# LayerNorm, attention and a routed FFN on one core: the normalisation of x moves from GpSimd to ScalarE, and three engines get new orders

**Profile.** The page is one execution under the profiler, slowest core; times in us unless marked ns, Lnnn a source line. Parts: engine busy times, 40 slices in busy tenths (PEclk is TensorE's granted clock), DMA queues, the critical chain, the costliest instruction groups (busy, mean ns, idle before and its releaser), DMA issues. The chain is left out here.

```text
span 674.0 us, 23267 instructions
## 1 busy us (share of the span) xinstructions
PE 567.5 (84%) x8972; PEld 323.5 (48%) x8972; DVE 506.5 (75%) x1001; ACT 416.7 (62%) x546; POOL 465.7 (69%) x797
## 2 busy tenths in 40 slices
PE   2377897998989798898979889897998999889985
PEld 1253453644546364454636445463644546454533
DVE  4499678787868878687877868787786877877722
ACT  1232577666657766665776666676656676767582
POOL 4673768677877767787676778777667867665364
PEclk9995799998989989898999989998988999999998
DMA  5453333453544445344534545453542544453221
GB/s 123 110 141 105 108 87 103 119 153 101 148 121 127 120 128 150 96 142 120 138 117 126 149 102 145 120 146 101 135 135 75 140 126 134 115 144 104 81 56 48
DMA packets 91094, 79.84 MB, mean 118 GB/s; under 512 B 27230, under 2 KB 74846, under 8 KB 90974
## 3 DMA queue, kind: packets, MB, share of 16 engines
q1 hardware_dynamic: 82834, 69.50, 38.2%
q10 hardware_dynamic: 8152, 8.85, 3.9%
HBM read 52.40 MB, written 25.13 MB: 115 GB/s over the span
## 5 line engine op out<-in xcount | busy, mean ns | idle before, releaser
L652 ACT ACTIVATE probs<-ring_ps 128x1024 f32<-128x1024 f32 x288 | 285.8, 1026 | 147.6 <-PE ring_ps L807 142.4
L1098 DVE TENSOR_REDUCE block_max<-ring_ps 128x16 f32<-128x1024 f32 x288 | 339.9, 1214 | 31.7 <-PE ring_ps L846 30.9
L495 POOL TENSOR_SCALAR_AFFINE_SELECT probs<-probs 64x256 f32<-64x256 f32 x512 | 202.9, 413 | 42.1 <-ACT probs L652 15.8
L871 PE MATMUL pv_ps<-probs,v_pad 128*32 128x512 f32 (+7 forms) x2048 | 163.5, 427 | 25.9 <-POOL probs L495 25.1
L807 PE MATMUL ring_ps<-q_stack,k_stack 51*64 51x512 bf16 (+7 forms) x2048 | 119.0, 297 | 28.0 <-DVE block_max L1098 25.3
L846 PE MATMUL ring_ps<-k_stack,q_stack 48*64 48x512 bf16 (+7 forms) x2048 | 120.0, 297 | 0.0
L871 PEld LDWEIGHTS pv_ps<-probs,v_pad 128*32 128x32 f32 x2048 | 51.9, 111 | 103.2 <-issue 58.0
L547 POOL TENSOR_TENSOR rope_b<-rope_a,parts 128x512 f32<-128x512 f32 x31 | 36.0, 1161 | 81.8 <-ACT parts L704 81.8
L807 PEld LDWEIGHTS ring_ps<-q_stack,k_stack 51*64 51x64 bf16 x2048 | 49.4, 108 | 85.3 <-issue 74.4
L837 PE MATMUL ring_ps<-mask 64*64 64x128 bf16 (+1 forms) x1152 | 69.7, 228 | 10.9 <-ACT probs L652 6.9
L672 ACT ACTIVATE hT<-misc_ps,b_sb 128x512 f32<-128x512 f32 x64 | 44.2, 691 | 41.5 <-PE misc_ps L909 41.5
(11 more groups left out here) (78 smaller groups left out, 610.5 us busy)
## 6 DMA issues: line engine op xcount, KB each, us to landing
w_sb<-in_L_ffn_W_dram SPq DMA_DIRECT2D x32, 256.0 KB, 2.9
pv_dram<-pv_sb ACTq DMA_DIRECT2D x30, 256.0 KB
q_parts_dram<-parts SPq DMA_DIRECT2D x64, 96.0 KB, 1.9
k_parts_dram<-parts SPq DMA_DIRECT2D x64, 96.0 KB, 2.0
q_stack<-q_parts_dram SPq DMA_DIRECT2D x64, 96.0 KB
k_stack<-k_parts_dram SPq DMA_DIRECT2D x63, 96.0 KB
x_in<-in_L_attn_x_dram SPq DMA_DIRECT2D x16, 256.0 KB, 4.7
q_stack<-q_parts_dram SPq DMA_DIRECT2D x64, 64.0 KB
```

What stands on the lines that cost most here:

```text
L495: pool.affine_select(out=view, in_=view, compare_op=ALU.is_ge, fill=0.0, base=0, pattern=[[0, view.shape[1]], [1, KB]], channel_multiplier ...
L652: nc.scalar.activation(probs[:, k % 9, :], scores_buf(k)[:, :], ACT.Exp, scale=SCALE)\
L871: last = nc.tensor.matmul(pv_ps[32 * p:32 * p + 32, KB * j:S], v_pad[par][:, j, PH * half + p, :], probs[:, ch, col:col + S - KB * j], sta ...
L1098: nc.vector.tensor_reduce(block_max[:, k // 9, k % 9, :], max_buf(k)[:, :].rearrange("q (a c) -> q a c", c=KB), AX.X, ALU.max).then_inc(bl ...
```

**Starting point.**

| | before |
|---|---|
| median of 3 runs | 675.41 us (672.65 to 678.41) |
| profiled execution, its own time | 675.7 us |
| its span | 674.0 us |
| mean granted TensorE clock | 0.949 |
| TensorE busy | 567.5 us (84%) |
| VectorE busy | 506.5 us (75%) |
| GpSimd busy | 465.7 us (69%) |
| ScalarE busy | 416.7 us (62%) |

**Computes.**

```python
# x: (16, 512, 128); 16 heads of 8; 8 experts, d_ff 512; all float32
def reference(x, w_qkv, w_out, Wr, br, W1, b1, W2, b2):
    xn = (x - mean(x)) / sqrt(var(x) + 1e-5)          # over the 128 features
    q, k, v = split(xn @ w_qkv, 3)                    # to 16 heads
    q, k = rope(q), rope(k)
    scores = where(causal, q @ k.T * 8 ** -0.5, finfo.min)
    attn = (softmax(scores) @ v) @ w_out
    top1 = argmax(mean(xn, axis=1) @ Wr + br)         # one expert for each batch row
    h = relu(xn @ W1[top1] + b1[top1])
    return x + attn + h @ W2[top1] + b2[top1]
```

**Change tried.** The normalisation of x, so far `(x - mean) * rstd` on GpSimd in gap 1, becomes `rstd * x + shift` on ScalarE in gap 4, with `shift = -mean * rstd` formed on VectorE in gap 3. On GpSimd, `last_part(b, 0)` of gap 3 and `rest(b, 1)` of gap 6 now stand behind the mask of their gap. On ScalarE, the copy of `pv` and the first conversion of q go from gap 1 to gap 0, the second conversion of q from gap 3 to gap 2, and the first of k from gap 6 to gap 5. On TensorE, the fifth part of the second half of `pv` goes from gap 1 to gap 0, behind the fourth.

```diff
-              9: (0, 1, 0), 10: (0, 1, 1), 11: (0, 1, 2), 0: (-1, 1, 3), 1: (-1, 1, 4)}
+              9: [(0, 1, 0)], 10: [(0, 1, 1)], 11: [(0, 1, 2)], 0: [(-1, 1, 3), (-1, 1, 4)]}
...
@@ GpSimd @@
                 pool.wait_ge(var_done, at(1, b, off, 0))
+                if later(v := at(TT, b, off - 1, TT - 1)):
+                    pool.wait_ge(xn_done, v)
                 pool.tensor_tensor(rstd[:, :], var_eps[:, :], minus_half[:, :], ALU.pow).then_inc(rstd_done, 1)
-
-            def ln_apply(b, off):
-                pool.wait_ge(rstd_done, at(1, b, off, 0))
-                for t in range(TT):
-                    tokens = x_in[(b + off) % 4][:, t, :]
-                    pool.tensor_scalar(tokens, tokens, mean_var[:, t, 0:1], rstd[:, t:t + 1],
-                                       ALU.subtract, ALU.mult).then_inc(xn_done, 1)
...
-                    if c == 3 and has(2) and b != -1:
-                        last_part(b, 0)
                     if c == 5 and has(2) and b != -1:
                         rotate(b, 1)
-                    if c == 6:
-                        if has(0):
-                            mask_group(b, 0, 4)
-                        if has(2) and b != -1:
-                            rest(b, 1)
+                    if c == 6 and has(0):
+                        mask_group(b, 0, 4)
...
                     if c == 1:
                         if has(2) and b != -1:
                             rest(b, 0)
-                        if has(4):
-                            ln_apply(b, 4)
+                    if c == 3 and has(2) and b != -1:
+                        last_part(b, 0)
+                    if c == 6 and has(2) and b != -1:
+                        rest(b, 1)
...
@@ ScalarE @@
+            def ln_apply(b, off):
+                act.wait_ge(shift_done, at(1, b, off - 3, 0))
+                for t in range(TT):
+                    tokens = x_in[(b + off) % 4][:, t, :]
+                    nc.scalar.activation(tokens, tokens, ACT.Identity, bias=shift[:, t:t + 1],
+                                         scale=rstd[:, t:t + 1]).then_inc(xn_done, 1)
...
-                    if c == 1:
+                    if c == 0:
+                        if has(2) and b != -1:
+                            part(b, 0, 0)
                         if has(-1):
                             copy_pv(b, -1, 1)
-                        if has(1) and b != -1:
-                            relu(b, 1, 1 - par, 2)
                         if has(-1) and b != B:
                             write_pv(b, -1, 1)
+                    if c == 1 and has(1) and b != -1:
+                        relu(b, 1, 1 - par, 2)
+                    if c == 2:
+                        if has(1) and b != -1:
+                            relu(b, 1, 1 - par, 3)
                         if has(2) and b != -1:
-                            part(b, 0, 0)
-                    if c == 2 and has(1) and b != -1:
-                        relu(b, 1, 1 - par, 3)
-                    if c == 3 and has(2) and b != -1:
-                        part(b, 0, 1)
+                            part(b, 0, 1)
+                    if c == 4 and has(4):
+                        ln_apply(b, 4)
                     if c == (3 if b == -1 else 5) and has(1):
                         copy_v(b, par)
-                    if c == 6 and has(2) and b != -1:
+                    if c == 5 and has(2) and b != -1:
                         part(b, 1, 0)
...
@@ VectorE @@
+            def ln_shift(b, off):
+                dve.wait_ge(rstd_done, at(1, b, off, 0))
+
+                if later(v := at(TT, b, off - 1, TT - 1)):
+                    dve.wait_ge(xn_done, v)
+                nc.vector.scalar_tensor_tensor(out=shift[:, :], in0=mean_var[:, :, 0], scalar=-1.0, in1=rstd[:, :],
+                                               op0=ALU.mult, op1=ALU.mult).then_inc(shift_done, 1)
...
+                    if c == 3 and has(4):
+                        ln_shift(b, 4)
```

More of the change, by code:

```diff
@@ L114, in layernorm_attention_moe_kernel @@
     PV_PARTS = [[0], [1, 7], [2, 6], [3, 5], [4]]
-    PV_GAP = {3: (0, 0, 0), 4: (0, 0, 1), 5: (0, 0, 2), 6: (0, 0, 3), 7: (0, 0, 4),
-              9: (0, 1, 0), 10: (0, 1, 1), 11: (0, 1, 2), 0: (-1, 1, 3), 1: (-1, 1, 4)}
+    PV_GAP = {3: [(0, 0, 0)], 4: [(0, 0, 1)], 5: [(0, 0, 2)], 6: [(0, 0, 3)], 7: [(0, 0, 4)],
+              9: [(0, 1, 0)], 10: [(0, 1, 1)], 11: [(0, 1, 2)], 0: [(-1, 1, 3), (-1, 1, 4)]}
     ROUTE = 96
@@ L172, in layernorm_attention_moe_kernel @@
         rstd = sb("rstd", [128, TT], fp32)
+        shift = sb("shift", [128, TT], fp32)
         minus_half = sb("minus_half", [128, TT], fp32)
@@ L230, in layernorm_attention_moe_kernel @@
         rstd_done = sem("rstd_done")
+        shift_done = sem("shift_done")
         xn_done = sem("xn_done")
@@ L1060, in step @@
                         fill_gap(c)
-                    if c in PV_GAP and has(PV_GAP[c][0]):
-                        off, half, i = PV_GAP[c]
-                        pv(b, off, par if off == 0 else 1 - par, half, i)
+                    for off, half, i in PV_GAP.get(c, []):
+                        if has(off):
+                            pv(b, off, par if off == 0 else 1 - par, half, i)
                     misc(b, par, c, has)
```

**Effect.** The edit saved 3.4% of the run time.

The changed kernel took 651.81 us (median of 4 runs, 650.35 to 656.39) beside 676.27 us of the kernel before (4 runs): ratio 0.9655, 95% interval 0.959 to 0.972, so 3.5% faster. The profiled execution took 650.35 us, its span is 648.6 us with a mean granted clock of 0.974.

What follows compares the result with a forecast made beforehand. TensorE was taken as the busiest engine, held up by GpSimd's late mask in gap 4. Sum: 675.4 - 25 (mask waits) - 12 (slower matmuls) + 8 (block maxima) = 646 us, range 635 to 661 in 8 of 10 cases.

Steps and rivals of the forecast that it cites:

- The mask waits go: Gap 4, second part of pv's first half: GpSimd's mask ends at about 389, TensorE no longer waits, 25 us go.
- The matmuls behind the pause get faster: TensorE's pv group and first projection matmul behind the pause speed up: 1.0 us a row, 12 us over 13 rows.
- TensorE's waits for block maxima grow: With TensorE busy over 90% and VectorE close behind, these waits may grow: 8 us taken back, a guess.
- The way to the other side: ScalarE holds back exps of gaps 1 and 5; 16 rows each lose 0.6 us net: 685 us; slower by over 1%: 0.03.
- ScalarE's four operations: Normalisation added in gap 4: 0.35 us each, 1.4 us in all, inside 4.71 us in which ScalarE sits idle.

**Why the prediction was right.**

The main cause of the 24.5 us gained (676.27 to 651.81): GpSimd's mask for the second part of pv was ready about 1.95 us after TensorE wanted it, once in each of 12 rows, and the change made it ready in time. Waits for masks fell from 25.1 to 2.1 us. It was shown in both directions. With the four normalising operations on GpSimd ahead of its idle time the kernel took 648.5 us and waited 2.1 us; with the same operations behind that idle time, directly ahead of the mask, and nothing else changed, it took 684.5 us and waited 27.0 us.

The forecast was 646 us: the time before, less two terms, plus a third. Its mechanism, a late mask and slower matmuls behind most of the waits for it, is what the runs show. The size of the third term was luck.

- **The mask waits go, 25 us.** Measured 23.0 us. The 52 operations are 13 groups of four, and I counted 13 rows; the first group runs in a step that has no pv yet, so 12 rows wait. 12 times 1.95 us is 23.4 us. The mask was also as early as forecast: it ended 1.2 us before TensorE wanted it, against 1.1 us by the forecast (389 against 390.1). What set that time was no longer the normalisation, though, but VectorE's share in the last part of the maxima, for which GpSimd waited 4.00 us.
- **The matmuls behind the pause get faster, 12 us.** Measured 11.1 us: 567.5 to 556.4 us of TensorE busy time for the same 8972 matmuls. The term came from one row in which the pv group behind the pause took 1.93 us and another in which it took 1.13 us, and this second row was no undisturbed one: it had the same pause, and there the clock fell only behind the pv group. So the reading was loose and the size came out near all the same. In the kernel before, the stretches behind the pause of both rows show it (columns: stretch and its length, busy time of PE, PEld, DVE, ACT, POOL, then the granted clock, the DMA share and GB/s):

```profile
351.00:352.00 1.00, 0.00 (x0) 0.00 (x0) 0.22 (x1) 0.66 (x1) 0.87 (x3) 0.99 0.02 4
352.00:353.00 1.00, 0.67 (x4) 0.20 (x8) 0.00 (x0) 0.00 (x0) 0.86 (x2) 0.50 0.03 5
353.00:354.00 1.00, 1.00 (x16) 0.37 (x8) 0.00 (x0) 0.00 (x0) 1.00 (x3) 0.50 0.11 24
354.00:355.00 1.00, 1.00 (x14) 0.73 (x7) 0.00 (x0) 0.00 (x0) 0.87 (x3) 0.50 0.05 8
355.00:356.00 1.00, 1.00 (x18) 0.48 (x21) 0.27 (x1) 0.00 (x0) 0.88 (x3) 0.81 0.18 37
...
391.00:392.00 1.00, 0.00 (x0) 0.00 (x0) 0.00 (x0) 0.39 (x1) 0.87 (x3) 1.00 0.03 4
392.00:393.00 1.00, 0.95 (x16) 0.42 (x16) 0.00 (x0) 0.00 (x0) 0.86 (x1) 0.97 0.05 8
393.00:394.00 1.00, 1.00 (x12) 0.80 (x3) 0.00 (x0) 0.00 (x0) 1.00 (x3) 0.50 0.05 8
394.00:395.00 1.00, 1.00 (x10) 0.33 (x13) 0.20 (x1) 0.00 (x0) 0.81 (x3) 0.50 0.03 4
```

  In the first row TensorE does nothing for 1.96 us, and the granted clock is 0.50, the lower of its levels (1.2 GHz), for about the three microseconds in which it then works. In the second row the fall comes 0.9 us after the pause. The mean granted clock over the run rose from 0.949 to 0.974. Between two kernels with the same instructions, without and with the wait, it was 0.977 and 0.941, and 15.0 us of busy time came with 24.9 us of waits. Some 1.2 us of these 15.0, and a part of the clock's difference (0.62 against 1.00 between 20 and 40 us), lie in the first 60 us, before any wait for a mask.
- **TensorE's waits for block maxima grow, 8 us taken back.** Measured 8.7 us (25.3 to 34.0). This was a guess, and its reason is not borne out: TensorE was to be busy over 90% of the time and is busy 86%. Moving the fifth part of pv back to gap 1 left the waits at 32.7 us, so they are not the price of that move. They lay at 29.1 to 36.9 us in every kernel whose mask was in time, but also at 29.5 us in the one in which the mask was made late again. Why they grow stays open.

The sum of what was measured, 23.0 + 11.1 - 8.7, is the 25.4 us by which the span fell. The forecast gain of 29 us was about 4 us too large, 3 us of it in the first two terms.

What the prediction missed is half of the cause. It blamed the 3.15 us of normalisation that stood ahead of the mask, and to take them away was enough. But GpSimd had also been idle 2.45 us just before them, waiting for a 0.63 us conversion that ScalarE did at the end of gap 1. The new orders move that conversion to gap 0, and this removes the same wait a second time. With the normalisation moved alone the kernel took 648.9 us, with the new orders alone 648.5 us, with both 651.8 us, and with nothing but that one conversion moved 644.7 us. The gains do not add up, because all of them make the same mask punctual and a mask that is earlier still brought nothing more: in the changed kernel GpSimd is idle 4.0 us ahead of it. Whether the remaining parts of the change cost something stays open: the ratio was 0.9655 (0.959 to 0.972) for the full change and 0.9518 (0.9463 to 0.9574) for the one conversion, but on two occasions.

The way to the other side that I named, ScalarE holding back the exponentials so that ring buffers come free late, did not happen: TensorE's waits for exponentials ahead of ring chunks fell, from 7.4 to 3.1 us. ScalarE's four operations were larger than my 0.35 us each: 0.483 us as a median, and 1.64 us for the four where they follow one another in the timeline, against 1.4 us forecast. They fit all the same: they end at 375.37, and the scores that the next exponential reads were finished only at 375.27 (374.88 and 0.39 us of matmuls), so at most 0.1 us was lost in this row. The Trainium skill, page "ScalarE: Activation LUTs", section "What ACT_TABLE_LOAD costs", gives, for an operation whose scale and bias are constants, 186 ns + 0.833 ns an element, and about 93 ns more for each operand that is a pointer to one value per partition; for 128 elements with both scale and bias such pointers this comes, as an estimate from that page, to 479 ns. The trace agrees: 483 ns. The 0.35 us were scaled down from an exp whose scale is a constant, and so missed the operands' price.

**What to carry to other kernels.**

When an engine that is 69% busy holds up another, look at the idle time it has just ahead of the late instruction before taking work off it: here it was idle 2.45 us for a neighbour's 0.63 us conversion, and moving that one conversion up brought 4.8%, at least as much as moving 41 us of work to another engine (3.9%). Put work that nobody waits for ahead of an engine's own wait, not behind it: here one place cost 36 us. Price a short wait of TensorE at more than its length: 24.9 us of waits cost 36 us here, as about 14 us of slower TensorE work came with them. And do not sum the gains of parts of a change that remove the same wait.

**What the runs showed of the hardware.**

- A pause of TensorE of only 1.95 us can bring its clock down, and need not. In the kernel before, 11 of the 12 pauses ahead of the mask were followed, within 1.2 us of their end, by about three microseconds at a granted clock of 0.50. The pause that ended at 430.97 was not: the clock stayed at 1.00 up to 440. In the kernel in which the mask was made late again, the clock also stayed at 1.00 behind the pauses of 2.0 us that ended at 200.53, 279.11 and 357.80. So the loss is to be taken as a mean: 11.1 us over 12 pauses, 0.9 us each. A few such stretches are left without any mask wait, four between 100 us and 600 us of the changed kernel, against twelve before.
- The small operation on VectorE that forms the shift, 128x4 elements, took 141 ns at the least and 377 ns as a median of 13. Why is not shown.
